# Third layer: feed-forward with tokens on partitions, statistics by VectorE, projection with features on partitions, neighbouring blocks overlapped

### What is the reference?

```python
x = x + s * g                                    # the end of each layer
xn = _layernorm(x, axis=-1)
s = _L2_attn_ref(xn, Wq, Wk, Wv, Wo, bo)
g = _silu(_L2_ffn_ref(xn, W_fc, ln_w, ln_b, W_proj))
x = x + s * g
...
# _L2_attn_ref: 16 heads of 8, causal linear attention
phi_q = jax.nn.elu(proj(Wq)) + 1.0
phi_k = jax.nn.elu(proj(Wk)) + 1.0
...
A = jnp.einsum('bhid,bhjd->bhij', q, k) * mask
num = jnp.einsum('bhij,bhjd->bhid', A, v) + jnp.einsum('bhid,bhde->bhie', q, S)
den = jnp.sum(A, axis=-1) + jnp.einsum('bhid,bhd->bhi', q, z) + EPS
out = num / den[..., None]
...
# _L2_ffn_ref: absmean gives weights of -1, 0 and 1
h = jnp.einsum('btd,hd->bth', x, absmean(W_fc))  # 128 -> 512
h = jax.nn.gelu(h, approximate=False)
h = layernorm(h, ln_w, ln_b)
return jnp.einsum('bth,dh->btd', h, absmean(W_proj))
```

### What does the change do?

The hidden layer gets tokens on partitions: the layer-normed tokens are now the stationary operand of the up product. VectorE takes mean and variance with bn_stats and bn_aggr and normalises; TensorE transposes the result, ScalarE copies it out of PSUM, and the projection runs with features on partitions, 512 tokens wide. The SiLU reads the projection in PSUM and adds the bias itself. The product with wo also comes with features on partitions; bo and the gate go into one VectorE instruction, whose result TensorE transposes before it is added to x. u_hi moves from GpSimd to ScalarE, all u_lo go to GpSimd. The division of the first three chunks is done at once. The qkv products of the first two chunks of the next block stand behind the fourth sums, ahead of the projection, and the output product, the update and the new x of a block stand inside the next one.

```diff
--- before.py
+++ after.py
@@ -1920,7 +1920,7 @@
         linear_tiles(m, sb)
         m["qkv_at"] = (3, 4, 3, 4)
         bank, psum = g["bank"], g["psum"]
-        bo = sb("bo", [P, D], F32)
+        bo = sb("bo", [P, 1], F32)
...
-        lnb_all = sb("lnb_all", [P, 4, P], F32)
         wproj_scaled = sb("wproj_scaled", [P, 4, D], F32)
...
-        mean_w = sb("mean_w", [P, P], F32)
...
-        cen = sb("cen", [P, 4, T], F32)
-        sq = sb("sq", [P, 4, T], F32)
...
-        z = sb("z", [P, NB, D], F32)
...
+        ffn_bias = sb("ffn_bias", [P, 1], F32)
+        nums = sb("nums", [P, NB, HW, H], F32)
+        dens = sb("dens", [P, NB, H], F32)
+        dens_inv = sb("dens_inv", [P, NB, H], F32)
+        hid = sb("hid", [P, NB, 4 * P], F32)
+        hid_norm = sb("hid_norm", [P, NB, 4 * P], F32)
+        hidT = sb("hidT", [P, 4, NB, P], F32)
+        hid_stats = sb("hid_stats", [P, NB, 6], F32)
+        hid_mean_var = sb("hid_mean_var", [P, NB, 2], F32)
+        hid_var_eps = sb("hid_var_eps", [P, NB], F32)
+        hid_rstd = sb("hid_rstd", [P, NB], F32)
+        s = signals(sems, layer, **{**PREP, **LIN, "den": 2, "den_inv": 2, "o": 2}, up=NB, hid=NB,
+                    hid_stats=NB, hid_mean_var=NB, hid_var_eps=1, hid_rstd=1, hid_norm=NB,
+                    hidT_ps=NB, hidT=NB, dn=1, updT=1)
...
-        ORDER = (1, 2, 3, 0)
+        hid_bank = (5, 6, 5, 6)
         block = ctx.enter_context(nc.Block())
         @block.sync
@@ -1967,64 +1970,83 @@
             prep_gpsimd(pool, s, m, 0)
             pool.wait_ge(s["rstd"].sem, s["rstd"].now(0, 1))
             pool.memset(m["v_one"][:, :, :, :], 1.0).then_inc(setup, 1)
...
+            def body(b):
                 linear_gpsimd_min(pool, s, m, b, 2)
                 linear_gpsimd_min(pool, s, m, b, 3)
...
+                linear_u_lo(pool, s, m, b, 0)
                 if b < B - 1:
                     prep_gpsimd(pool, s, m, b + 1)
...
+                linear_u_lo(pool, s, m, b, 1)
+                pool.wait_ge(s["hid_var_eps"].sem, s["hid_var_eps"].now(b, 1))
+                pool.wait_ge(s["hid_norm"].sem, s["hid_norm"].before(b, NB))
+                pool.tensor_tensor(hid_rstd[:, :], hid_var_eps[:, :], m["minus_half"][:, 0:NB],
+                                   ALU.pow).then_inc(s["hid_rstd"].sem, 1)
+                linear_u_lo(pool, s, m, b, 2)
+                linear_u_lo(pool, s, m, b, 3)
+                if b < B - 1:
+                    linear_gpsimd_min(pool, s, m, b + 1, 0)
+                    linear_gpsimd_min(pool, s, m, b + 1, 1)
+            linear_gpsimd_min(pool, s, m, 0, 0)
+            linear_gpsimd_min(pool, s, m, 0, 1)
+            for b in range(B):
+                body(b)
         @block.scalar
         def _(act):
+            def u_high(b, i):
+                act.wait_ge(s["u"].sem, s["u"].now(b, i + 1))
+                act.wait_ge(s["s_ps"].sem, s["s_ps"].before(b, NB))
+                act.activation(m["u_hi"][:, i, :], m["u"][:, i % 2, :], ACT.Copy)\
+                    .then_inc(s["u_hi"].sem, 1)
+            def gelu(b, i):
+                act.wait_ge(s["up"].sem, s["up"].now(b, i + 1))
+                act.wait_ge(s["hid_norm"].sem, s["hid_norm"].before(b, i + 1))
+                act.activation(hid[:, i, :], bank[hid_bank[i]][:, :], ACT.Gelu)\
+                    .then_inc(s["hid"].sem, 1)
+            def body(b):
+                u_high(b, 0)
+                linear_scalar(act, s, m, b, 2, bank)
+                linear_scalar(act, s, m, b, 3, bank)
+                u_high(b, 1)
+                for i in range(NB):
+                    gelu(b, i)
+                u_high(b, 2)
+                if b < B - 1:
+                    prep_scalar(act, s, m, b + 1, bank[7], "xnT")
+                    prep_scalar(act, s, m, b + 1, bank[7], "xnT_hi")
+                u_high(b, 3)
+                for i in range(NB):
+                    act.wait_ge(s["hidT_ps"].sem, s["hidT_ps"].now(b, i + 1))
+                    act.wait_ge(s["dn"].sem, s["dn"].before(b, 1))
+                    act.activation(hidT[:, :, i, :],
+                                   bank[hid_bank[i]][:, :].rearrange("p (c t) -> p c t", c=4),
+                                   ACT.Copy).then_inc(s["hidT"].sem, 1)
+                act.wait_ge(s["dn"].sem, s["dn"].now(b, 1))
+                act.wait_ge(s["upd"].sem, s["upd"].before(b, 1))
+                act.activation(m["gate"][:, :], bank[7][:, :], ACT.Silu, bias=ffn_bias[:, :])\
+                    .then_inc(s["gate"].sem, 1)
+                if b < B - 1:
+                    act.preload_act_table_set(EXP_LN)
+                    linear_scalar(act, s, m, b + 1, 0, bank)
+                    linear_scalar(act, s, m, b + 1, 1, bank)
+                act.wait_ge(s["oT_ps"].sem, s["oT_ps"].now(b, 1))
+                act.activation(m["oT"][:, :], bank[7][:, :], ACT.Copy).then_inc(s["oT"].sem, 1)
             act.preload_act_table_set(EXP_LN)
...
+            prep_scalar(act, s, m, 0, bank[7], "xnT")
+            prep_scalar(act, s, m, 0, bank[7], "xnT_hi")
+            act.wait_ge(setup, 1)
+            act.wait_ge(ternary, 15)
+            linear_scalar(act, s, m, 0, 0, bank)
+            linear_scalar(act, s, m, 0, 1, bank)
             for b in range(B):
...
+                body(b)
         def ternary_weights(dve):
@@ -2049,14 +2071,12 @@
                 dve.tensor_tensor(w[:, :, :].rearrange("p c f -> p (c f)"), above[:, n, :],
                                   below[:, n, :], ALU.subtract).then_inc(ternary, 1)
...
             dve.wait_ge(ternary, 10)
             for c in range(4):
                 dve.tensor_scalar(wproj_scaled[:, c, :], wproj[:, c, :], lnw[:, c:c + 1], None,
                                   ALU.mult).then_inc(ternary, 1)
             dve.wait_ge(gamma_ps, 2)
...
+            dve.tensor_copy(ffn_bias[:, :], bank[1][:, 0:1]).then_inc(ternary, 1)
         @block.vector
         def _(dve):
@@ -2064,146 +2084,236 @@
             prep_vector_xn(dve, s, m, 0)
             prep_vector_lo(dve, s, m, 0)
             dve.wait_ge(w_small, N_SMALL)
...
+            dve.wait_ge(setup, 1)
             ternary_weights(dve)
...
+            def sums(b, i):
+                dve.wait_ge(s["s_ps"].sem, s["s_ps"].now(b, i + 1))
+                if i:
+                    dve.wait_ge(s["num"].sem, s["num"].now(b, i))
+                else:
+                    dve.wait_ge(s["o"].sem, s["o"].before(b, 2))
+                phi_q = m["phi"][:, i, 0:D].unsqueeze(1).unsqueeze(1).to_broadcast([P, 3, 3, D])
+                dve.tensor_tensor(m["w"][:, :].rearrange("p (k e x) -> p k e x", k=3, e=3),
+                                  psum[:, 0:3, 0:UB].rearrange("p k (e x) -> p k e x", e=3),
+                                  phi_q, ALU.mult).then_inc(s["w"].sem, 1)
+                dve.wait_ge(s["w"].sem, s["w"].now(b, i + 1))
+                dve.tensor_reduce(nums[:, i, :, :],
+                                  m["w"][:, :].rearrange("p (e h d) -> p e h d", e=HW, h=H),
+                                  AX.X, ALU.add).then_inc(s["num"].sem, 1)
+            def divide(b, n, lo, hi):
+                dve.wait_ge(s["num"].sem, s["num"].now(b, hi))
+                dve.tensor_scalar(dens[:, lo:hi, :], nums[:, lo:hi, HD, :], 1e-5, None, ALU.add)\
+                    .then_inc(s["den"].sem, 1)
+                dve.wait_ge(s["den"].sem, s["den"].now(b, n))
+                dve.reciprocal(dens_inv[:, lo:hi, :], dens[:, lo:hi, :])\
+                    .then_inc(s["den_inv"].sem, 1)
+                dve.wait_ge(s["den_inv"].sem, s["den_inv"].now(b, n))
+                dve.wait_ge(s["oT_ps"].sem, s["oT_ps"].before(b, 1))
+                for i in range(lo, hi):
+                    last = dve.tensor_tensor(
+                        m["o"][:, i, :].rearrange("p (h e) -> p e h", h=H), nums[:, i, 0:HD, :],
+                        dens_inv[:, i, :].unsqueeze(1).to_broadcast([P, HD, H]), ALU.mult)
+                last.then_inc(s["o"].sem, 1)
+            def hidden_stats(b):
+                dve.wait_ge(s["hid_norm"].sem, s["hid_norm"].before(b, NB))
+                for i in range(NB):
+                    dve.wait_ge(s["hid"].sem, s["hid"].now(b, i + 1))
+                    dve.sem_inc(m["passed"], 1)
+                    dve.bn_stats(hid_stats[:, i, :], hid[:, i, :]).then_inc(s["hid_stats"].sem, 1)
+                for i in range(NB):
+                    dve.wait_ge(s["hid_stats"].sem, s["hid_stats"].now(b, i + 1))
+                    dve.sem_inc(m["passed"], 1)
+                    dve.bn_aggr(hid_mean_var[:, i, :], hid_stats[:, i, :])\
+                        .then_inc(s["hid_mean_var"].sem, 1)
+                dve.wait_ge(s["hid_mean_var"].sem, s["hid_mean_var"].now(b, NB))
+                dve.wait_ge(s["hid_rstd"].sem, s["hid_rstd"].before(b, 1))
+                dve.tensor_scalar(hid_var_eps[:, :], hid_mean_var[:, :, 1], LN_EPS, None, ALU.add)\
+                    .then_inc(s["hid_var_eps"].sem, 1)
```

(190 more changed lines are left out.)

37 lines of the change are left out of this document (removed).

### What did one profiled run look like?

How to read it: one execution, slowest core, us unless ns; L and a number is a source line. 1 busy time by engine, 2 the same in 40 slices (tenths; PEclk the granted TensorE clock), 3 DMA queues, 4 the chain that set the end, 5 groups by cost and what they waited for, 6 DMA issues and landing times. The chain is left out here.

```text
span 2406.9 us, 45397 instructions
## 1 busy us (share of the span) xinstructions
PE 2010.6 (84%) x12706; PEld 1498.3 (62%) x12707; DVE 1707.8 (71%) x4654; ACT 1042.2 (43%) x2112; POOL 1111.8 (46%) x1193
## 2 busy tenths in 40 slices
PE   3999999996799999999917777756899999998994
PEld 2666666664566666669915555645666666666993
DVE  4777787776777777745447868767888888885444
ACT  3333333332366566655523233221454554554663
POOL 1222222222365556545533434333777777775444
PEclk9999999996799999999967888875999999999997
DMA  7200000001100000012220000011000000001224
GB/s 250 97 1 1 1 1 1 1 1 49 41 14 10 12 10 12 10 40 75 74 94 1 1 1 1 1 31 62 10 10 11 11 8 11 10 8 33 72 69 130
DMA packets 43224, 76.57 MB, mean 32 GB/s; under 512 B 8966, under 2 KB 32646, under 8 KB 42118
## 3 DMA queue, kind: packets, MB, share of 16 engines
q1 hardware_dynamic: 29644, 52.97, 6.7%
q0 software_dynamic: 9216, 19.94, 2.5%
q10 hardware_dynamic: 4224, 2.10, 0.3%
HBM read 52.96 MB, written 35.00 MB: 37 GB/s over the span
## 5 line engine op out<-in xcount | busy, mean ns | idle before, releaser
L842 DVE CUSTOM_DVE_ANT_0 psum<-psum,causal_q 128x512 f32<-128x512 f32 (+3 forms) x1024 | 472.6, 521 | 80.6 <-PE psum L1059 75.7
L578 ACT ACTIVATE probs<-psum 128x384 f32<-128x384 f32 (+1 forms) x768 | 347.9, 527 | 197.5 <-PE psum L1083 195.8
L448 POOL TENSOR_SCALAR qm<-q,head_mask 16x512 fp32r<-16x512 f32 x256 | 177.0, 702 | 272.1 <-PE psum L1083 188.1
L1059 PE MATMUL psum<-k,qm 96*128 96x256 f32 (+2 forms) x1024 | 251.5, 352 | 55.3 <-DVE neg_max L842 33.2
L1059 PEld LDWEIGHTS psum<-k,qm 96*128 96x128 f32 x1024 | 172.3, 194 | 114.5 <-issue 29.4
L509 POOL DMA_INDIRECT y_rows<-probs,to_row x160 | 154.9, 968 | 191.5 <-ACT probs L647 165.3
L1083 PE MATMUL psum<-qm,k 128*128 128x256 f32 (+2 forms) x1024 | 228.3, 345 | 0.0
L439 POOL TENSOR_SCALAR qm<-q,head_mask 96x512 fp32r<-96x512 f32 x256 | 187.4, 735 | 73.7 <-DVE q L810 66.9
L1341 POOL TENSOR_TENSOR u_lo<-u,u_hi 128x1152 fp32r<-128x1152 f32 x48 | 127.1, 2649 | 159.0 <-ACT u_hi L1564 157.7
L1103 PE MATMUL psum<-probs,vs 128*32 128x128 f32 (+3 forms) x2048 | 193.8, 452 | 3.9 <-DVE probs L852 3.3
L163 PE MATMUL psum<-xnT_hi,wup_hi 128*128 128x512 f32 x272 | 151.4, 557 | 35.3 <-issue 16.5
(11 more groups left out here) (270 smaller groups left out, 4693.6 us busy)
## 6 DMA issues: line engine op xcount, KB each, us to landing
xs<-sorted SPq DMA_DIRECT2D x84, 144.0 KB
probs<-y_rows SPq DMA_DIRECT2D x32, 256.0 KB, 4.2
wup<-l_wup SPq DMA_DIRECT2D x2, 2048.0 KB, 8.1
wdn<-l_wdn SPq DMA_DIRECT2D x2, 2048.0 KB, 8.2
y_rows<-probs,to_row POOLq DMA_INDIRECT x160, 2.2
stage<-l_wup SPq DMA_DIRECT2D x17, 128.0 KB, 2.4
x_res<-L_attn_x ACTq DMA_DIRECT2D x8, 256.0 KB, 6.9
sorted<-tok,place POOLq DMA_INDIRECT x128, 2.4
```

The source lines that it names most:

```text
L448: pool.tensor_scalar(qm[96:112, h % QM, :], q4[96:112, gr, :].bitcast(F32), g["head_mask"][96:112, h:h + 1], 1.0, ALU.mult, ALU.mult).then ...
L578: act.activation(probs[:, h % RH, at:at + n], bank[c][:, lo:lo + n], ACT.Exp, scale=float(HD) ** -0.5).then_inc(s["probs"].sem, 1)
L842: dve.tensor_tensor_reduce(src[:, lo:lo + n], src[:, lo:lo + n], g["causal_q"][:, T - n:T], -1.0, 3e38, ALU.add, ALU.min, neg_max[:, h // ...
L1059: last = pe.matmul(out[:, lo:lo + n], qm[0:96, h % QM, i * P:(i + 1) * P], k4[0:96, gr, 0:n], start=lo == 0, stop=True, skip_group_check=True)
```

### What were the times without the change?

| what | value |
|---|---|
| time, median of 3 | 2412.62 us (2411.84 to 2413.01) |
| the profiled execution | 2408.7 us, span 2406.9 us |
| busy over the whole span | PE 84%, DVE 71%, ACT 43%, POOL 46% |
| third layer in the span | from about 1240 to 1612 us, slices 21 to 26 of 40 |
| mean granted TensorE clock over the span | 0.918 of full speed |
| VectorE add of 16 columns, L1372, at 1425.21 us | 0.17 us |

### What was expected?

A chain crossing engines, with waits at hand-overs and the seam, was taken as the bound. Period 43.0 to 38.5 us gains 31.5 us over seven seams, less about 4 for the tail: 27 us, so 2385 us, between 2366 and 2403.

### Faster or slower?

Change in run time: -2.8%.

| what | before | after |
|---|---|---|
| time, median of 4 | 2412.23 us (2402.75 to 2413.01) | 2341.55 us (2337.71 to 2344.70) |
| ratio, 95% interval | | 0.9715 [0.9685, 0.9746] |
| span of the profiled execution | 2406.9 us | 2335.9 us |
| third layer, from its first statistics to the fourth layer's | 364.8 us | 313.4 us |
| fourth layer, from its first statistics to the end | 791.9 us | 774.1 us |

The kernel is 70.7 us faster, against 27 us forecast. The spans differ by 71.0 us: 51.4 us went in the third layer, 17.8 us in the fourth, whose code is the same in both kernels, and 1.8 us before the third.

The account below looks back on a forecast made before the run.

Parts of the forecast that it names:

- the new chain from engine to engine: Third layer, one block: from TensorE's fourth sums through projection, phi, u_lo and VectorE's work, 36.7 us, 38.5 with delays.
- the new period of a block: Third layer: each block falls from about 43.0 to 38.5 us, gaining 4.5 us on seven seams, 31.5 us.
- the tail: End of the third layer: the last block's tail gets longer and takes about 4 us off the gain.
- TensorE's work: Third layer: TensorE loses about 4 us per block by estimate, but is not the bound; the new order decides.
- both table loads in series: ScalarE between blocks: two table loads, 1.3 us each, counted one after the other within the 9.9 us until phi.
- two qkv products: TensorE behind the fourth sums: two products ahead of the projection, 1.6 us of the 9.9 us until phi.
- The second stretch: After phi: u (1.4), u_hi and the later exps and mins (3.1), u_lo on GpSimd (2.6), reaching 17.0 us.
- The rest: Behind u_lo: VectorE nearly without a gap, then TensorE's last sums, 19.7 us, plus 1.8 us for delays.
- allowance for delays: Whole block: 1.8 us for delays beside GpSimd's u_lo and stretches at the lower clock.
- Statistics and normalisation: VectorE in each third-layer block: the new statistics and normalisation take about 5.4 us by estimate.
- the last sums: TensorE at the end of a block: the sums behind VectorE's work take 2.3 us.
- The strongest way to the other side: Between blocks: projection, table loads and GpSimd in series with dearer hand-overs, period 44 us, kernel about 2424 us; slower 0.08.

### Why was the prediction right in its sign and wrong in its size?

The forecast was 2385 us, 27 us faster, in a range from 2366 to 2403; the kernel took 2341.55. The direction was right, and so was the new chain from engine to engine, to within 3.4 us of its 38.5. Three terms were wrong: the layer behind the change was taken to stay as it was (17.8 us), the new period of a block was put too long (15.3 us), and the tail was charged with a loss (8.1 us).

**The main cause of the gain is waits that VectorE no longer has inside a block of the third layer.** The layer went from 364.8 to 313.4 us, and seven of its blocks from 42.8 to 36.1 us each. Of these 6.7 us a block, 4.1 were gained between a block's first phi and its last multiplication of the sums (w), and 2.5 at the seam, between that and the next block's phi. In the first stretch the kernel before made VectorE wait for TensorE's variance products, and for the sums queued behind them: 33.2 us over seven blocks, against 1.5 after. With three quarters of these products left out, the kernel before ran 28.4 us faster in this layer, for 22 us of matmuls. The forecast had said of TensorE's work that it was not the bound, and gave its loss no price of its own. That step doesn't hold for these products, although the chain that it added up is one without their wait.

At the seam the update moved into the next block pays for what the rest of the change adds there. With the output product, the update and the new x put back at the end of each block, the changed kernel took 2376.5 us, and its third layer 347.2 us instead of 313.4, with the same instructions; its seams took 12.1 us, against 7.3 in the changed kernel and 9.9 in the kernel before. So about 2.2 of the 4.8 us that the move is worth at a seam make good a seam that the projection and the table load lengthen, and 2.5 are gain.

**The period of a block was put at 38.5 us and came out at 36.1** (1268.57 to 1521.55 us, seven blocks), against 42.8 before: 46.8 us gained over seven blocks, not 31.5. For the block from 1339.96 to 1375.06 us the chain can be laid beside the forecast. From the end of the fourth sums to the end of the next phi it had 9.9 us and took 8.4: it counted both table loads in series, but the SiLU's 1.28 us ran under ScalarE's wait for the projection, and two qkv products took 1.3 us rather than 1.6. The second stretch, up to the end of the first u_lo, had 7.1 and took 6.6. The rest had 21.5, with 1.8 us of allowance for delays, and took 20.2. Statistics and normalisation took 7.0 us rather than 5.4, because one normalisation beside u_lo took 2.80 us instead of 0.53, so that the allowance was needed. But the last sums ended 1.4 us behind VectorE's last reduce, not 2.3, as most of their matmuls ran under it. Most of the other blocks had a lower granted clock and took longer (37.1 us at 0.72), and the mean is 36.1. The ScalarE price agrees with the Trainium skill, page "ScalarE: Activation LUTs", section "What ACT_TABLE_LOAD costs", in its 1283 ns for the load. The same section adds a drain of about 1.4 us to every switch, and here the trace differs: the exp follows the load within 0.01 us. What a load costs the chain depends on whether the engine is waiting at the time.

**The tail was charged with 4 us and gave back 4.** The last block and what follows took 43.3 us before and 39.2 us after. The forecast charged the output product and the update behind the last block as if they were new there; the kernel before had them there too, and the rest of the last block is shorter, as in the others.

**17.8 us came from a layer that the change does not touch,** and no term of the forecast was about it. VectorE's attention loop in the fourth layer is 328 instructions long and turns five times. In the kernel before it idled for 2.1 to 2.4 us at each turn, with nothing to wait for that the profile shows, and a turn took 65.4 to 66.4 us instead of 62.0. As compiled, the changed third layer has 47 more VectorE instructions, which moved the loop, and the pauses were gone. It is the place of the loop and nothing else in the change: 47 instructions without effect added to the kernel before took its fourth layer from 791.9 to 773.9 us, and 48 added to the kernel after brought it from 774.1 to 792.3. A later start of the layer alone, by 7 us, left the pauses in (796.3 us).

The sum: 27 forecast, 15.3 from the period, 8.1 from the tail, 17.8 from the fourth layer, 0.5 from the set-up and 1.8 from ahead of the layer (no cause sought) make 70.5, against spans that differ by 71.0; the 0.5 left over is the forecast's own 27.5, put at 27.

The strongest way to the other side, a series of projection, table loads and GpSimd's work between blocks with dearer hand-overs, is there as a chain but not at that price: VectorE idles for 3.7 us of it, and the rest lies under its own fourth multiplication, reduce and division.

Left open: why a pause of 2.1 us lengthens a turn by 3.3, what the move of the update alone would do to the kernel before, and how the gain of the other parts divides between the new statistics, u_hi on ScalarE and the qkv products ahead of the projection.

### What carries over to other kernels?

Where engines take turns in a chain, look for the waits inside a block (variance products that VectorE waited for cost 28.4 us here), and at the instructions between the last work of one block and the first of the next (their place was worth 33.8 us in the new order). Undoing a part of a change tells what it is worth beside the other parts, not what it took away from the kernel before; lay both traces side by side for that. A pause can cost more than its length: 2.1 us of VectorE here cost 3.3 us a turn at an unchanged clock. When a change moves a stage that it does not touch, look for idle time on "issue" at the turns of its loops, before you credit or blame the change; a few instructions without effect, put ahead of the loop, tell it apart.

### What did the runs show of the hardware?

- A loop of 328 instructions on VectorE cost 2.1 us of idle time a turn, or none, by where it began: with it at 3425, 3432 and 3520 it paused, at 3458 and 3472 not. Pieces of 128 instructions, of which the loop may touch three but not four, fit all five places. That is an inference from these five. Pieces of 256, of which it may touch two but not three, don't fit, wherever their borders lie: the loop would pause in one stretch of 71 places out of 256, and 97, 104 and 192 (the places that paused, modulo 256) don't fit in 71. Other lengths, and where exactly the borders lie, are not settled. One of the profile's two instruction queues moved 90 packets and 0.74 MB before and 66 packets and 0.54 MB after, about 8 KB each. It moved 90 to 92 packets in every run with pauses and 65 or 66 in every run without, which points to instructions being fetched again in the pauses.
- In the kernel before without three quarters of the variance products, whose granted clock stayed at 1.00 behind four of its five pauses, a turn of this loop took 65.2 to 65.3 us, against 62.0 without a pause. In the kernel before with its fourth layer started 7 us later, three turns with the clock down to 0.50 behind the pause took 67.0 to 67.3 us.
- The Trainium skill, page "Runtime: NRT & Kernel Launch", section "Instruction fetch mechanics", says that a taken branch whose target is outside a window of two pages of 16 KiB (256 instructions) stalls until the page is fetched. The runs agree on the stall, 2.1 to 2.4 us a turn; the page length is not what they show.
- VectorE's normalisation of 128x512 took 0.53 us as a rule, but 2.80 to 2.90 us once in each block, where it ran beside GpSimd's u_lo, so that four of them took 4.17 us. In the kernel before, an addition of 16 columns took 1.05 or 1.06 us in each of the eight places where it ran beside u_lo, and 0.17 us elsewhere.
